# Perceiver block on eight cores: query and key weights loaded in whole rows, query sums made one at a time, filler ahead of the fold

## The edit

The query weights come in one load of 8 KB a partition, the key weights too, and the key weights' whole load now stands ahead of the first context's. TensorE waits for all query weights, and then makes the two products of each of the 8 query sums one behind the other. Behind the queries it waits for the first group of biased queries, multiplies 4 matmuls of filler (8 instructions), and waits for the whole key weights ahead of the first fold.

```diff
-WARM = {"start": 9, "norm": 8, "features": 7, "mask": 1, "halves": 1, "divide": 3, "copy": 2, "center": 4}
+WARM = {"start": 9, "key_weights": 4, "norm": 8, "features": 7, "mask": 1, "halves": 1, "divide": 3, "copy": 2, "center": 4}
...
-        ld = {n: sem(f"{n}_loaded") for n in ("x", "bq", "bk", "bv", "bo", "gate", "wv", "wo", "lw")}
-        wq_ld = [sem(f"query_weights_loaded{kc}") for kc in range(KC)]
-        wk_ld = [sem(f"key_weights_loaded{i}") for i in range(2)]
+        ld = {n: sem(f"{n}_loaded") for n in ("x", "wq", "wk", "bq", "bk", "bv", "bo", "gate", "wv", "wo", "lw")}
...
             sp.dma_start(x[:], a["x"]).then_inc(ld["x"], 16)
-            for kc in range(KC):
-                sp.dma_start(wq[:, kc], a["wqT"][:, kc]).then_inc(wq_ld[kc], 16)
-
-            def load_wk(i):
-                w = slice(4 * i, 4 * i + 4)
-                sp.dma_start(wk[:, w], a["wk"][:, w]).then_inc(wk_ld[i], 16)
+            sp.dma_start(wq[:], a["wqT"]).then_inc(ld["wq"], 16)
+            sp.dma_start(wk[:], a["wk"]).then_inc(ld["wk"], 16)
...
-            load_wk(0)
             load_ct(0)
-            load_wk(1)
             sp.dma_start(bk_sb[:], a["bk"]).then_inc(ld["bk"], 16)
...
-            for kc in range(KC):
-                pe.wait_ge(wq_ld[kc], 16)
-                for hp in range(HP):
+            pe.wait_ge(ld["wq"], 16)
+            for hp in range(HP):
+                for kc in range(KC):
                     ins = mm(ps[:, Q_BANK[hp // 4] + hp % 4, 0:P], wq[:, kc, hp * P:(hp + 1) * P], xT[:, kc, :],
                              start=kc == 0, stop=kc == KC - 1)
-                    if kc == KC - 1 and hp % 4 == 3:
-                        ins.then_inc(q_made, 1)
+                if hp % 4 == 3:
+                    ins.then_inc(q_made, 1)
...
                 if dt == 0:
-                    pe.wait_ge(wk_ld[g], 16)
                     pe.wait_ge(q_ready, g + 1)
...
+            pe.wait_ge(q_ready, 1)
+            keep_warm(WARM["key_weights"], FOLD_BANK[0][0][0])
+            pe.wait_ge(ld["wk"], 16)
             for g in range(2):
                 for dt in range(KC):
                     fold(g, dt)
```

## The program it belongs to

```python
def _L0_xattn_ref(queries, keys, values, Wq, bq, Wk, bk, Wv, bv, Wo, bo):
    q = (queries @ Wq.T + bq).reshape(b_s, nq, H, D_K).transpose(0, 2, 1, 3)
    k = (keys @ Wk.T + bk).reshape(b_s, nk, H, D_K).transpose(0, 2, 1, 3)
    v = (values @ Wv.T + bv).reshape(b_s, nk, H, D_V).transpose(0, 2, 1, 3)
    att = jnp.einsum('bhqd,bhkd->bhqk', q, k) / jnp.sqrt(jnp.float32(D_K))
    att = jax.nn.softmax(att, axis=-1)
    out = jnp.einsum('bhqk,bhkd->bhqd', att, v)
    out = out.transpose(0, 2, 1, 3).reshape(b_s, nq, H * D_V)
    return out @ Wo.T + bo
...
x = x + _L0_xattn_ref(_layernorm(x, axis=-1), ctx_1024, ctx_1024, ...)
x = x + _L0_attn_ref(_layernorm(x, axis=-1), ...)
x = x + _L0_ffn_ref(_layernorm(x, axis=-1), ...)
```

## Where the time went without the edit

| what | us |
|---|---|
| median of 3 executions | 113.39 (113.02 to 114.33) |
| the profiled execution, its own time | 114.13 |
| its span on the slowest core (core 2) | 112.3 |
| spans of cores 0 to 7 | 110.3, 109.9, 112.3, 110.2, 109.8, 110.7, 110.5, 110.7 |
| TensorE busy on core 2 | 103.0 (92%) |
| VectorE, ScalarE, GpSimd busy on core 2 | 58.0, 61.1, 77.4 |

### One profiled run, no edit

The page is one execution under the profiler, slowest core; times in us unless marked ns, Lnnn a source line. Parts: engine busy times, 40 slices in busy tenths (PEclk is TensorE's granted clock), DMA queues, the critical chain, the costliest instruction groups (busy, mean ns, idle before and its releaser), DMA issues.

```text
span 112.3 us, 2433 instructions; the slowest of 8 cores (109.8 to 112.3 us)
## 1 busy us (share of the span) xinstructions
PE 103.0 (92%) x940; PEld 92.3 (82%) x940; DVE 58.0 (52%) x161; ACT 61.1 (54%) x139; POOL 77.4 (69%) x75
## 2 busy tenths in 40 slices
PE   4939999979999999999997978989999999999990
PEld 4919998758889898887995956969989999999990
DVE  0430048799868959640317395368972344313431
ACT  4100029353739677997602599464559668664520
POOL 5300019899999495789994079999507999999900
PEclk9999999999999999999999999999999999999999
DMA  3799997999899617400799999700003910000001
GB/s 54 55 254 401 190 293 178 315 367 349 275 332 352 258 49 253 173 0 0 259 292 278 299 286 381 311 7 6 0 0 105 347 61 0 6 0 0 0 0 47
DMA packets 5564, 19.18 MB, mean 171 GB/s; under 512 B 1073, under 2 KB 2866, under 8 KB 4018
## 3 DMA queue, kind: packets, MB, share of 16 engines
q1 hardware_dynamic: 5410, 19.03, 54.0%
q10 hardware_dynamic: 144, 0.00, 0.1%
HBM read 18.90 MB, written 0.13 MB: 170 GB/s over the span
## 4 chain that ended last, share of the span: by engine, by line
PE 71%; DVE 16%; DMA 6%; issue 2%; ACT 2%; SPq 0%
PE ps L954 7%; DMA wq<-in_wqT 6%; PE ps L956 6%; PE ps L955 6%; PE ps L979 6%; PE ps L1024 4%; PE ps L1234 4%; PE ps L1229 4%; PE ps L1228 4%; PE ps L1070 4%; PE ps L993 3%; PE ps L1139 3%; PE ps L1084 3%; PE ps L1244 3%; PE ps L1027 2%; PE ps L1152 2%
## 5 line engine op out<-in xcount | busy, mean ns | idle before, releaser
L493 POOL TENSOR_TENSOR fw_l<-fw_raw,fw_h 128x768 fp32r<-128x768 f32 (+2 forms) x30 | 50.2, 1717 | 7.5 <-ACT fw_h L521 7.5
L521 ACT ACTIVATE fw_h<-fw_raw 128x768 fp32r<-128x768 f32 (+2 forms) x30 | 21.9, 791 | 0.0
L928 DVE TENSOR_TENSOR hT_l<-ps,hT_h 128x384 fp32r<-128x384 f32 (+1 forms) x10 | 5.3, 530 | 16.2 <-ACT hT_h L521 16.1
L1228 PE MATMUL ps<-fw_h,x_h 128*128 128x384 f32 (+1 forms) x38 | 13.3, 351 | 0.2 <-ACT x_h L521 0.2
L962 PE MATMUL ps<-ident 128*128 128x128 f32 x70 | 11.4, 318 | 1.6 <-POOL ident L435 1.6
L1229 PE MATMUL ps<-fw_l,x_h 128*128 128x384 f32 (+1 forms) x38 | 12.6, 333 | 0.0
L962 PEld LDWEIGHTS ps<-ident 128*128 128x128 f32 x70 | 10.6, 228 | 2.2 <-POOL ident L435 1.6
L559 ACT ACTIVATE ps<-ps,mx 128x257 f32<-128x257 f32 x16 | 7.1, 447 | 5.8 <-DVE mx L768 3.7
L657 ACT ACTIVATE sg<-ps,lnt 128x384 f32<-128x384 f32 (+1 forms) x10 | 5.4, 555 | 7.9 <-PE ps L1234 6.1
L1234 PE MATMUL ps<-fw_h,x_l 128*128 128x384 f32 (+1 forms) x38 | 9.7, 336 | 0.0
L453 POOL COPY bkd<-bk_sb 64x8 f32<-64x8 f32 x2 | 0.4, 194 | 12.2 <-DMA bk_sb<-in_bk 12.2
(11 more groups left out here) (149 smaller groups left out, 246.8 us busy)
## 6 DMA issues: line engine op xcount, KB each, us to landing
fw_raw<-in_ffn SPq DMA_DIRECT2D x9, 1152.0 KB, 12.5
ct<-in_ctxT SPq DMA_DIRECT2D x4, 258.0 KB, 12.1
wq<-in_wqT SPq DMA_DIRECT2D x2, 512.0 KB, 7.6
wk<-in_wk SPq DMA_DIRECT2D x2, 512.0 KB, 10.0
cn<-in_ctx SPq DMA_DIRECT2D x4, 256.0 KB, 10.3
wv<-in_wvT SPq DMA_DIRECT2D x1, 1024.0 KB, 15.0
wo<-in_woT SPq DMA_DIRECT2D x1, 1024.0 KB, 15.2
lw<-in_lwT SPq DMA_DIRECT2D x1, 1024.0 KB, 17.2
```

Source lines behind the costliest of these rows:

```text
L493: nc.gpsimd.tensor_tensor(fw_l[s][:, w], fw_raw[s][:, w], f32(fw_h[s][:, w]), ALU.subtract).then_inc(fw_low, 1)
L521: return nc.scalar.activation(dst, src, ACT.Identity)
L1228: mm(dst, x3_h[:, kc, :], weights(fw_h, kc), start=kc == 0, stop=False)
```

## A guess before measuring

Loads and TensorE in the first 15 us were taken to set the fold start, and one chain behind it the end. A fold 2 us later than core 2's 14.97 gave 113.4 + 2.0 = 115.4 us, range 113.0 to 116.8.

## Timing with the edit

The kernel now needs 1.8% more time.

The changed kernel takes 115.73 us (median of six executions); the ratio to the kernel before is 1.018, with a 95% interval of 1.010 to 1.026. The kernel before took 114.06 us beside it (median of six). The change makes the kernel slower by about 2 us, with 1.2 and 3.0 us as the ends of the interval. The profiled execution took 115.01 us, with a span of 113.2 us on its slowest core. Executions in which one die was held at a lower granted clock are left out of every comparison, which leaves one execution for each of the two kernels with filler at another place (the other five of the one with filler ahead of the queries took 122.6 to 123.3 us), and the ratios also leave out those over 1.5% above the fastest of their kernel, such as one of 115.39 us of the kernel before, with which the ratio would be 1.015.

A forecast was written before the change was run, and what follows sets the result against it.

The forecast's parts named there:

- a core's span is its fold start plus a constant: Behind the first fold the work is one chain: a core's span is its fold start plus 97.3 to 97.5 us.
- whole query weights delay the queries and make them slow on all cores: Query stage: start at 9.8 us on core 2, 9.1 on core 4, not 8.4 or 6.5; then 5.5 to 6.6 us long.
- The pause ahead of them: TensorE's idling ahead of the queries: to grow from 1.83 to some 3.2 us on core 2, about 3 on the others.
- the filler adds 0.9 to 1.6 us: Filler between queries and first fold: 8 instructions of 0.11 to 0.2 us each, 0.9 to 1.6 us in all.
- whole query weights land when the second half did: Query load ahead of the queries: whole weights land when both halves had, at 9.8 us on core 2, 9.1 on core 4.
- key weights land near 14 us: Key load ahead of the first fold: the whole key weights land near 14 us; core 2's halves landed at 11.0 and 14.7.
- they would not bind: First fold: key weights landing near 14 us do not hold it up; queries end at about 15.3 us, 16.4 on the latest core.
- TensorE on the late core of the kernel before had slowed in its pause: Core 2's query stage before: TensorE slowed after idling 1.83 us, running 32 instructions in 6.60 us, 206 ns each.
- The sum: Whole kernel: 113.4 us plus 2.0 us for the later fold start gives 115.4 us.

## Review

### Why the kernel became slower, and how far the prediction was right

The fold of the key weights into the queries starts 2.0 us later in the mean of the eight cores (13.1 us before, 15.1 after), and everything behind it follows as one chain: span less fold start is 97.2 to 97.6 us on all eight cores, before and after. The kernel went from 114.06 to 115.73 us, a ratio of 1.018 (1.010 to 1.026).

**The main cause is the filler ahead of the fold, about 1.1 us.** With it taken out of the changed kernel the ratio fell from 1.018 to 1.005, the mean span of the cores from 112.5 to 111.4 us and the mean of the slowest spans from 113.9 to 112.7 us (111.9 before). These figures compare runs made at different times, but the traces agree: on all eight cores the filler stands between the end of the queries and the fold and takes 1.0 us. It was put where TensorE could wait for key weights, but in the changed kernel these land at 11.4 to 12.2 us and the queries end at 13.5 to 15.1 us. There is no wait to fill. The kernel before does have such a wait, on most cores but not on the late one, and the late one is the metric.

**The rest comes from waiting for all of the query weights: 0.5% (0.05 to 1.0) by the ratio, 0.9 us by the slowest spans (111.85 us before, 112.73 without the filler).** Without the filler no core waits for key weights. The whole query weights are there at 7.6 to 8.8 us; before, cores began with half of them at 6.5 to 8.4. After the longer pause (1.6 to 2.6 us) all eight cores ran most of the queries at TensorE's slow clock, in 5.4 to 6.7 us, where before five took about 4.1 and three 5.2 to 6.6. With filler in that pause the same queries, started at the same time, took 3.81 us on all cores, so it is the clock and not the load that makes them slow. The Trainium skill, page "TensorE: Matmul & The Clock Gate", Part 1, says that "the default state is throttled, and activity releases the throttle". The trace agrees: the first filler began slowly on all eight cores (weight loads of 333 ns, 192 when fast), and the granted clock of one core of the changed kernel, which had begun its queries fast, reads 0.50 from 10 to 12 us, which is the 1.2 GHz level.

**The parts do not add up, since the fold waits for the later of two things.** Put alone into the kernel before, the whole query load with its order of products cost 0.6% (0.2 to 1.0), the whole key load 1.0% (0.2 to 1.9), and both without the filler 0.5% (0.05 to 1.0). With only the keys changed, the fold waits for keys on five cores, and they land at 13.1 us in the mean; with both, they land at 11.8 us and the queries end later still.

The steps of the prediction:

- That a core's span is its fold start plus a constant, and that whole query weights delay the queries and make them slow on all cores: right. Forecast were 5.5 to 6.6 us, measured 5.4 to 6.7. The pause ahead of them was over-sized: 3 us forecast, 1.6 to 2.6 measured.
- That the filler adds 0.9 to 1.6 us: right, at the low end. It stands on the slowest core's chain of waits with 0.89 us, and took 1.1 us off the slowest span when removed.
- That whole query weights land when the second half did (9.8 us on the core then slowest): wrong by 1.0 us. The second halves had landed at 8.7 to 10.0 us, the whole load at 7.6 to 8.8. So the queries of the latest core ended at 15.1 us, not 16.4, and its fold started at 16.0, not 17; on the six usual cores it started at 14.5 to 15.4 us, not 16.3. Landings vary, though: without the filler ahead of the fold one core got the same load at 10.4 us.
- That key weights land near 14 us: wrong by 2 us (11.4 to 12.2). That they would not bind was right.
- That TensorE on the late core of the kernel before had slowed in its pause: most likely wrong. Its weight loads took 333 ns from its first filler on, no instruction ahead of its queries was fast, and its clock record shows no fall, so it seems never to have become fast. What set this core apart stays open: another core ran its filler at the start just as slowly and was fast by its queries at 7.05 us.
- The sum came out right, 115.4 forecast and 115.73 measured, and that is in part luck, since two errors of opposite sign met. The fold was forecast 1 us too late for the profile. Against that, I started from the fold at 14.97 us of a profiled execution that was itself above the median (114.13 against 113.39 us). The slowest span over many executions is 111.9 us before and 113.9 after, a step of 2.0 us, where the two profiles alone show 0.9: the one after is the quickest of its six executions.

During the study my belief that the key load was harmless fell too: changed alone it made five cores wait 1.3 to 2.3 us for keys, on one until 14.9 us, and the kernel 1.0% slower.

What stays open: why the key load alone costs as much as 1.0% in the time, with so wide an interval and a profile whose slowest core waited for query weights; why whole key weights land about 1 us sooner behind a whole load of query weights (11.7 to 12.0 us in the mean of the cores) than behind two halves (12.8 and 13.1); and the time that filler in the query pause would bring, which rests on one execution of 114.16 us.

### What to carry to other kernels

Filler belongs in a wait that exists on the slowest core, and has to be checked there in the kernel as it will be: on six cores the kernel before had room for it, the late core had none, and with the new loads no core had any. Joining two loads removes an early start of the consumer. Where the consumer is TensorE it can cost twice, by the later start and by the slow clock after the longer pause, and here the slow clock was the larger part: bridging that pause moved the mean fold start from 15.1 back to 13.3 us. With several cores, read the fold start (or whatever starts the common chain) on all of them and in the mean, because one profile's slowest core is a draw.

### What the runs showed of the hardware that I had not expected

The granted clock in the record is not always TensorE's state. On core 7 of the kernel after it reads 1.00 in the stretch of these weight loads, which took 333 ns (192 when fast):

```profile
10.00:12.00 2.00, 2.00 (x11) 1.00 0.88 288
```

```profile
L971 PEld LDWEIGHTS ps<-xT,wq x10: 288/333/333, 8.9 to 10.8; 128*128 128x128 f32 x10
```

The Trainium skill warns, in "Seeing it yourself" on the page "TensorE: Matmul & The Clock Gate", that the clock gate's events in a profile were seen to be unreliable and should be cross-checked. The trace agrees: of the eight cores of the kernel after, the record falls to 0.50 on five (0, 1, 2, 5 and 6), and stays at 1.00 on the three (3, 4 and 7) of which no weight load of the filler at the start and of the first queries took 192 ns.

In the kernel with 16 more filler instructions in the query pause a wait appeared far from the edit, ahead of the last product of the linear attention. It is 0.2 to 1.3 us long on six cores and missing on cores 4 and 5, which ran at a granted clock of 0.83 and came to it 5 us later; no core of the kernels before and after shows one there. On core 7:

```profile
73.23 0.48 PE L1185 MATMUL ps<-lw,oT 128*128 128x256 f32 x1 [1.31 <-issue]
```

Up to the product ahead of it this kernel keeps the pace of the changed one to 0.02 us, counted from the fold; behind it, it is 0.4 to 1.6 us later. At the end of the span, still counted from the fold, 98.1 to 98.5 us have passed on these six cores, against 97.2 to 97.6 us in the kernels before and after. What causes this wait was not tested.
